# New order of the lead-in of a conditioned transformer block: first two groups' leftover features in fp32, two groups normalised on GpSimd, the gates' products ahead of the units

**Profiler page.** The page is one execution under the profiler, slowest core; times in us unless marked ns, Lnnn a source line. Parts: engine busy times, 40 slices in busy tenths (PEclk is TensorE's granted clock), DMA queues, the critical chain, the costliest instruction groups (busy, mean ns, idle before and its releaser), DMA issues.

```text
span 154.1 us, 4975 instructions
## 1 busy us (share of the span) xinstructions
PE 145.9 (95%) x1941; PEld 116.5 (76%) x1941; DVE 98.8 (64%) x290; ACT 91.6 (59%) x215; POOL 82.6 (54%) x238
## 2 busy tenths in 40 slices
PE   7988798999999999999999999999999999999992
PEld 2666566687877778788878887776799889888882
DVE  6579899478698698898788888863263443111102
ACT  3057975477888585496477568558942652562240
POOL 7107741744685973682780883647658777412110
PEclk9999999999999999999999999999999999999999
DMA  2892350004720049100100000000000111110111
GB/s 72 245 268 56 96 189 4 22 16 137 195 79 18 19 98 210 34 7 4 28 5 4 24 7 0 6 0 4 0 0 4 40 40 38 43 38 0 38 38 38
DMA packets 11832, 8.35 MB, mean 54 GB/s; under 512 B 1097, under 2 KB 11138, under 8 KB 11810
## 3 DMA queue, kind: packets, MB, share of 16 engines
q1 hardware_dynamic: 11810, 8.05, 19.6%
HBM read 6.23 MB, written 1.20 MB: 48 GB/s over the span
## 4 chain that ended last, share of the span: by engine, by line
PE 78%; DVE 12%; issue 2%; ACT 2%; DMA 2%; SPq 2%; ACTq 0%; DVEq 0%
PE upper L1224 13%; PE upper L926 9%; PE lower L917 8%; PE upper L907 7%; PE lower L977 6%; PE upper L898 6%; PE upper L977 5%; PE upper L867 3%; DVE nm L725 3%; PE upper L933 2%; PE lower L954 2%; DVE nm L731 2%; DMA k<-kt 2%; PE lower L943 2%; PE upper L910 2%
## 5 line engine op out<-in xcount | busy, mean ns | idle before, releaser
L506 ACT ACTIVATE ex<-lower 128x1024 f32<-128x1024 f32 x32 | 31.0, 1020 | 23.0 <-PE lower L917 23.0
L725 DVE TENSOR_REDUCE nm<-upper 128x4 f32<-128x512 f32 x32 | 20.6, 685 | 6.6 <-PE upper L910 6.6
L1224 PE MATMUL upper<-w,hg 128*128 128x144 f32 (+2 forms) x160 | 21.3, 286 | 0.0
L1224 PEld LDWEIGHTS upper<-w,hg 128*128 128x128 f32 (+2 forms) x160 | 20.2, 189 | 0.6
L731 DVE TENSOR_REDUCE nm<-upper 128x8 f32<-128x1024 f32 x16 | 19.4, 1215 | 0.0
L556 ACT ACTIVATE hg<-lower 128x256 f32<-128x256 f32 (+1 forms) x21 | 7.9, 382 | 16.9 <-PE lower L978 16.7
L926 PE MATMUL upper<-ex,vp 128*32 128x128 f32 x512 | 17.3, 276 | 0.4 <-DVE nm L725 0.4
L372 POOL TENSOR_TENSOR km<-kt,few 128x768 f32<-128x768 f32 x6 | 8.8, 1468 | 15.2 <-ACT kt L528 15.2
L907 PE MATMUL upper<-km,qt 32*128 32x384 f32 x128 | 14.8, 531 | 1.1 <-DVE qa L739 0.6
L835 DVE TENSOR_TENSOR fr<-upper,gates 128x144 f32<-128x144 f32 x16 | 4.7, 305 | 16.3 <-PE upper L1224 16.2
L926 PEld LDWEIGHTS upper<-ex,vp 128*32 128x32 f32 x512 | 13.0, 109 | 2.6 <-issue 0.9
(11 more groups left out here) (161 smaller groups left out, 337.0 us busy)
## 6 DMA issues: line engine op xcount, KB each, us to landing
gates<-gate_d SPq DMA_DIRECT2D x1, 1152.0 KB, 7.4
out_x<-yo SPq DMA_DIRECT2D x7, 144.0 KB, 1.9
gates<-gate_d SPq DMA_DIRECT2D x1, 864.0 KB, 6.3
xs<-in_x SPq DMA_DIRECT2D x4, 144.0 KB, 2.6
xs<-in_x SPq DMA_DIRECT2D x2, 288.0 KB, 5.7
bl<-left_d SPq DMA_DIRECT2D x1, 512.0 KB, 4.9
qt<-kt SPq DMA_DIRECT2D x6, 64.0 KB
k<-kt SPq DMA_DIRECT2D x24, 9.0 KB
```

The costliest lines, as they stand in the source:

```text
L506: nc.scalar.activation(ex[:, b % 2, 2 * i:2 * i + 2, :], lower[:, 2 * i:2 * i + 2, :], ACT.Exp, scale=SCALE).then_inc(ex_ready, 1)
L725: nc.vector.tensor_reduce(nm[:, r, TILE * j + MROW:TILE * j + MROW + 4], bank(4 + j).rearrange("p (h m) -> p h m", h=4), AX.X, ALU.max, ne ...
L1224: mm = nc.tensor.matmul(bank(6 + b)[:, 0:D], hg[0:n, g % 2, c, b * N:(b + 1) * N], w2[0:n, c, :], start=(c == 0), stop=(c == NCH - 1))
```

**Starting point.**

| what | value |
|---|---|
| time, median of 3 runs | 155.75 us (154.97 to 156.51) |
| the profiled execution's own time | 156.13 us |
| its span | 154.1 us |
| TensorE (PE) busy | 145.9 us, 95% |
| VectorE (DVE) busy | 98.8 us, 64% |
| ScalarE (ACT) busy | 91.6 us, 59% |
| GpSimd (POOL) busy | 82.6 us, 54% |
| chain that ended last | PE 78%, DVE 12%, issue 2%, ACT 2%, DMA 2% |

**Computes.**

```python
B, N, D, H = 16, 128, 144, 16        # x: (16, 128, 144), t_emb: (16, 144)
ada = silu(t_emb) @ w_ada + b_ada
shift_a, scale_a, gate_a, shift_f, scale_f, gate_f = split(ada, 6, axis=-1)
x = x + gate_a[:, None, :] * attn(modulate(ln(x), shift_a, scale_a), w_qkv, b_qkv, w_proj, b_proj)
h = modulate(ln(x), shift_f, scale_f)          # ln(x) * (1 + scale) + shift
h = gelu(h @ w_fc1 + b_fc1, approximate=True) @ w_fc2 + b_fc2
out = x + gate_f[:, None, :] * h
# attn: softmax(q k^T / sqrt(9)) v per head, then the projection
```

**Modification.**

- The leftover shift and scale come to all partitions by DMA alone, in two halves (`bl[0]`, `bl[1]`); `ones`, `spread` and `bl_first` are gone. Group 1 is treated as group 0 was: its 16 leftover features are modulated in fp32 (`left_first`, on ScalarE) and multiplied by `wf`, with no `left_parts(1)`.
- GpSimd normalises groups 1 and 2, multiplies the condition by its sigmoid, clears `wf`, and clears `vp` ahead of its smaller memsets; it writes the ones of `vp`, as VectorE did before. The memset of the row of `hg` stands at VectorE's start.
- Batches 0 and 1 get their statistics, normalisation and transposition one by one. TensorE transposes batch 0 between its twelve fillers (there before too) and the condition's product. Two fillers behind the transposition are gone.
- The first weights of the condition are loaded from ScalarE's queue. The masks (`few`) and the rest of `wa` stand earlier in the queue.
- The product for the gates, and the one for the second shift and scale, move out of units 0 and 1 to before and behind the first `turn_maxima`.
- Batch 0 gets keys first, then queries, then the fourth heads' chunk (`C_B`); before, the latter came first. `weight_casts` and `weight_adds` are reordered.

```diff
+            def left_rows_out(f):
+                sp.wait_ge(rows_ready, 2 * f + 2)
+                sp.dma_start(left_d[f], left_r[:, 2 * f * LEFT:2 * (f + 1) * LEFT]).then_inc(left_out[f], 16)
+
+            def left_rows_in(f):
+                src = left_d[f]
+                sp.wait_ge(left_out[f], 16)
+                sp.dma_start(bl[f][:, :, :], bass.AP(tensor=src.tensor, offset=src.offset,
+                             ap=[[0, P], [1, B * 2 * LEFT]])).then_inc(bl_in[f], 16)
...
             sp.dma_start(cs[:, :, :], cond).then_inc(cond_in, 16)
             x_load(0)
-            sp.dma_start(wa[:, :, 0:2 * D], w_ada[:, :, 0:2 * D]).then_inc(wa_in[0], 16)
             sp.dma_start(wm[:, C_K:C_Q], w_main[:, C_K:C_Q]).then_inc(wk_in, 16)
+            sp.wait_ge(wf_zero, 1)
             sp.dma_start(wf[0:2 * LEFT, :], w_few).then_inc(wf_in, 16)
+            sp.dma_start(few[:, :], masks).then_inc(few_in, 16)
             sp.dma_start(wm[:, C_Q:C_P], w_main[:, C_Q:C_P]).then_inc(wqv_in, 16)
             x_load(1)
-            sp.dma_start(few[:, :], masks).then_inc(few_in, 16)
+            sp.dma_start(wa[:, :, 2 * D:6 * D], w_ada[:, :, 2 * D:6 * D]).then_inc(wa_in[1], 16)
             x_load(2)
             left_rows_load(0, 0, C_P)
-            sp.dma_start(wa[:, :, 2 * D:6 * D], w_ada[:, :, 2 * D:6 * D]).then_inc(wa_in[1], 16)
             x_load(3)
+            left_rows_out(0)
             x_load(4)
             x_load(5)
             left_rows_load(1, C_P, C_F)
+            left_rows_in(0)
             sp.dma_start(wm[:, C_P:C_F], w_main[:, C_P:C_F]).then_inc(wp_in, 16)
 
-            sp.wait_ge(rows_ready, 4)
-            sp.dma_start(left_d, left_r[:, :]).then_inc(left_out, 16)
-            sp.wait_ge(left_out, 16)
-            sp.dma_start(bl[:, :, :], bass.AP(tensor=left_d.tensor, offset=left_d.offset,
-                         ap=[[0, P], [1, B * 4 * LEFT]])).then_inc(bl_in, 16)
+            left_rows_out(1)
+            sp.wait_ge(gates_copied, 1)
+            sp.dma_start(gate_d, gate_r[:, :]).then_inc(gate_out, 16)
             left_rows_load(2, C_F, WCOLS)
+            left_rows_in(1)
...
+            nc.gpsimd.memset(wf[:, :], 0.0).then_inc(wf_zero, 1)
             nc.gpsimd.memset(ident[:, :], 0.0).then_inc(ident_zero, 1)
...
+            nc.gpsimd.memset(vp[:, :, :].rearrange("p r w -> p (r w)"), 0.0).then_inc(slots_set, 1)
+            pool.wait_ge(silu_step, 2)
+            nc.gpsimd.tensor_tensor(ct[:, 0, :], cs[:, 0, :], ce[:, 0, :], ALU.mult).then_inc(silu_ready, 1)
+            nc.gpsimd.tensor_tensor(ct[0:CBIAS, 1, :], cs[0:CBIAS, 1, :], ce[0:CBIAS, 1, :], ALU.mult).then_inc(silu_ready, 1)
+            pool.wait_ge(ones_set, 1)
+            for b in range(GB):
+                pool.wait_ge(ve_first, b + 1)
+                nc.gpsimd.tensor_tensor(rs[:, b:b + 1], ve[:, b:b + 1], mhalf[:, 0:1], ALU.pow).then_inc(rs_first, 1)
             nc.gpsimd.memset(zeros[:, :], 0.0).then_inc(ones_set, 1)
             nc.gpsimd.memset(epsilon[:, :], EPS).then_inc(ones_set, 1)
             nc.gpsimd.memset(lt[:, :, :, SPLIT_ROWS:LROWS], 1.0).then_inc(ones_set, 1)
             nc.gpsimd.memset(alt[:, :, SPLIT_ROWS:LROWS], 1.0).then_inc(ones_set, 1)
             nc.gpsimd.memset(nm[:, :, :].rearrange("p r w -> p (r w)"), 0.0).then_inc(ones_set, 1)
-            nc.gpsimd.memset(vp[:, :, :].rearrange("p r w -> p (r w)"), 0.0).then_inc(slots_set, 1)
+            pool.wait_ge(slots_set, 1)
+            for r in range(VRING):
+                nc.gpsimd.memset(slots(r)[:, :, :, HD], 1.0).then_inc(slots_set, 1)
             pool.wait_ge(ones_set, 6)
+
+            def normalise_first(g):
+                for b in range(g * GB, (g + 1) * GB):
+                    pool.wait_ge(rs_ready, g)
+                    ins = nc.gpsimd.tensor_scalar(xn[:, g, b % GB, :], xs[:, b, :], mv[:, b, 0:1], rs[:, b:b + 1],
+                                                  ALU.subtract, ALU.mult)
+                ins.then_inc(xn_ready, 1)
...
-            rstd(0)
             rstd(1)
-            pool.wait_ge(first_ready, 1)
-            left_parts(1)
+            normalise_first(1)
+            weight_adds(0)
+            weight_adds(1)
             rstd(2)
-            for step in range(4):
-                weight_adds(step)
+            normalise_first(2)
+            pool.wait_ge(bl_in[0], 16)
             left_parts(2)
+            weight_adds(2)
+            weight_adds(3)
...
+            act.dma_start(wa[:, :, 0:2 * D], w_ada[:, :, 0:2 * D]).then_inc(wa_in[0], 16)
             act.wait_ge(cond_in, 16)
             nc.scalar.activation(ce[:, :], cs[:, :], ACT.Exp, scale=-1.0).then_inc(silu_exp, 1)
 
-
             act.wait_ge(ada_done, 1)
-            nc.scalar.activation(mod[:, 1, :], bank(3)[:, 0:B], ACT.Copy, bias=1.0).then_inc(mod_ready, 1)
-            nc.scalar.activation(modl[:, 1, :], bank(3)[0:LEFT, B:2 * B], ACT.Copy, bias=1.0).then_inc(mod_ready, 1)
+            for q in range(2):
+                nc.scalar.activation(mod[:, q, :], bank(2 + q)[:, 0:B], ACT.Copy, bias=float(q)).then_inc(mod_ready, 1)
+            for q in range(2):
+                nc.scalar.activation(modl[:, q, :], bank(2 + q)[0:LEFT, B:2 * B], ACT.Copy, bias=float(q)).then_inc(mod_ready, 1)
...
+            def modulate_first(b, src):
+                act.wait_ge((xt_first, xt_done)[b], 1)
+                nc.scalar.activation(ht[:, 0, tok(b)], src, ACT.Identity, bias=mod[:, 0, b:b + 1],
+                                     scale=mod[:, 1, b:b + 1]).then_inc(ht_ready, 1)
+
+            def left_first(G, src):
+                for b in range(G * GB, (G + 1) * GB):
+                    nc.scalar.activation(hlf[0:LEFT, b * N:(b + 1) * N], src[:, tok(b)], ACT.Identity,
+                                         bias=modl[:, 0, b:b + 1], scale=modl[:, 1, b:b + 1]).then_inc(hlf_ready, 1)
...
-            left_rows_copy(0, bank(0)[0:B])
             act.wait_ge(mod_ready, 4)
+            modulate_first(0, bank(1)[:, 0:N])
+            left_rows_copy(0, bank(0)[0:B, 448:448 + 2 * LEFT])
+            modulate_first(1, bank(2)[:, 0:N])
             act.wait_ge(few_in, 16)
-            modulate(0, bank(1))
             first_copies(0, bank(6)[:, 0:N], bank(7)[:, 0:N])
-            act.wait_ge(spread_done, 1)
-            nc.scalar.activation(bl_first[:, :, :].rearrange("p b w -> p (b w)"), bank(0)[:, 0:FIRST * 2 * LEFT],
-                                 ACT.Copy).then_inc(first_ready, 1)
             weight_casts(0)
             weight_casts(1)
-            first_copies(1, bank(3)[:, 0:N], bank(3)[:, N:2 * N])
-            left_rows_copy(1, bank(0)[0:B, P:P + 2 * LEFT])
+            first_copies(1, bank(3)[:, 0:N], bank(0)[:, 0:N])
+            act.wait_ge(gates_done, 1)
+            nc.scalar.activation(gate_r[:, :], bank(0)[0:B, N:N + 2 * D], ACT.Copy).then_inc(gates_copied, 1)
+            left_rows_copy(1, bank(0)[0:B, 416:416 + 2 * LEFT])
             modulate(1, bank(1))
-            left_copy(1)
+            act.wait_ge(hlf_zero, 2)
+            left_first(1, bank(2)[0:LEFT, 0:GT])
+            act.wait_ge(f1_mod_done, 1)
+            for q in range(2):
+                nc.scalar.activation(mod[:, 2 + q, :], bank(3)[:, 3 * N + q * B:3 * N + (q + 1) * B], ACT.Copy,
+                                     bias=float(q)).then_inc(mod_ready, 1)
             weight_casts(2)
-            weight_casts(3)
             exponents(0)
+            queries_copy(1)
             keys_copy(1)
-            queries_copy(1)
             modulate(2, bank(1))
             left_copy(2)
+            weight_casts(3)
+            act.wait_ge(mod_ready, 6)
...
-            nc.vector.memset(ones[:, :], 1.0).then_inc(set_by_dve, 1)
             nc.vector.memset(hlf[:, :], 0.0).then_inc(hlf_zero, 1)
             dve.wait_ge(hlf_zero, 1)
-            nc.vector.memset(hlf[0:2 * LEFT, :], 1.0).then_inc(set_by_dve, 1)
-            nc.vector.memset(wf[2 * LEFT:P // 2, :], 0.0).then_inc(set_by_dve, 1)
-            nc.vector.memset(wf[P // 2:P, :], 0.0).then_inc(set_by_dve, 1)
...
+            dve.wait_ge(x_in[0], 16)
+            for b in range(GB):
+                nc.vector.bn_stats(st[:, b, :], xs[:, b, :]).then_inc(stat_step, 1)
+                dve.wait_ge(stat_step, b + 1)
+                nc.vector.bn_aggr(mv[:, b, :], st[:, b, :]).then_inc(mv_ready, 1)
+                dve.wait_ge(mv_ready, b + 1)
+                nc.vector.tensor_scalar(ve[:, b:b + 1], mv[:, b, 1:2], EPS, None, ALU.add).then_inc(ve_first, 1)
...
+                dve.wait_ge(rs_first, b + 1)
+                nc.vector.tensor_scalar(xn[:, 0, b, :], xs[:, b, :], mv[:, b, 0:1], rs[:, b:b + 1],
+                                        ALU.subtract, ALU.mult).then_inc((xn_first, xn_ready)[b], 1)
+            dve.wait_ge(hlf_zero, 2)
             dve.wait_ge(mod_ready, 4)
-            dve.wait_ge(xt_done, 1)
             for b in range(GB):
```

(163 more changed lines are left out.)

73 lines of the change are left out of this document (17 added, 56 removed).

**Predicted.** A VectorE-then-TensorE chain to about 24.7 us, then TensorE almost without a gap, was taken as the bound; 3.8 us removed less 1.5 given back left 2.3 net, so 153.4 us, between 151.7 and 155.6.

**Effect.** New time over old: 1.007, so slower.

The kernel did not get faster. Its median rose from 155.51 us to 159.05 us (156.05 to 161.44, 17 timed runs of each kernel). Every ratio in this text compares only executions within 1.5% of the fastest of their kernel, which here are those with a mean granted TensorE clock of 0.986 or more. The ratio of the changed kernel to the one before is 1.007, 95% interval 1.0038 to 1.0102.

| mean granted clock | executions | time, us |
|---|---|---|
| 0.998 to 1.0 | 4 | 156.05 to 156.57 |
| 0.989 | 3 | 157.09 to 157.59 |
| 0.976 to 0.978 | 7 | 159.03 to 159.53 |
| 0.966 to 0.968 | 3 | 159.78 to 160.47 |
| 0.957 | 1 | 161.44 |

The account below looks back on a forecast made before the run.

Parts of the forecast that it names:

- second normalisation out, last fp32 chunk in: Lead-in: VectorE's 0.72 us normalisation leaves the chain for GpSimd; group 2's last fp32 leftover chunk gives 0.4 us back.
- gates' product and a memset out: TensorE-paced units: removing the gates' condition product gains 1.07 us; moving one gelu row's memset to the start gains 0.48.
- second product out: TensorE-paced units: moving the product for the second shift and scale away gains 0.92 us, called certain where it stood.
- VectorE's wait for TensorE in unit 0: VectorE idled 1.63 us awaiting a transposition behind the first product, so TensorE paced that unit and both products were certain gains.
- counting three chunks: Second group's leftover product becomes two fp32 passes, costing some 0.4 us in each of three chunks, only the last unhidden.
- 0.5 us for the delayed scores: Lead-in: the second product, run before batch 1's scores, delays them by up to 0.92 us; counted as 0.5 back.
- the lost first normalisation: Lead-in: the first maxima's transposition waits for ScalarE's copies until about 15.7 us, largely losing the 0.59 us gain; 0.6 back.
- The gain from moving the second pair of normalisations: Lead-in: the second of two VectorE normalisations, 0.72 us, leaves the chain by going to GpSimd.
- The way to a longer time that the prediction named: If VectorE paced units 0 and 1 and all new lead-in waits added up: about 157.4 us; slower by over 1% had 0.09.

**Why the prediction was wrong.**

A time of 153.4 us was predicted, between 151.7 and 155.6, 1.5% faster. The median came out at 159.05 us, 3.5 us above the kernel before, and by the executions that kept a clock near full 0.7% above it (ratio 1.007). Two things failed, of about equal size: the clock was left out, which cost some 2.7 us, and the sum of gains and costs was wrong even at full clock, by another 2.7 us.

**Main cause of the slower median: TensorE's clock, which the prediction left out.** The change gives TensorE less to do at the start: right behind the twelve dummy products (fillers) it waits for batch 0's normalisation, and two later fillers are gone. In the profiled execution it idled 0.89 us and then made products with only 16 columns; from about 8 to 18 us the granted clock was 0.50, that is 1.2 GHz, where the kernel before had 1.00. One fp32 product of the same form took 0.64 us in place of 0.39. With the idle time filled again (sixteen fillers at the start and the two put back, nothing else changed) the median fell to 156.65 us, 0.79 above the kernel before in place of 3.54, and the profiled execution was 3.54 us ahead by the scores of batch 1. The Trainium skill, "TensorE: Matmul & The Clock Gate", section "What's actually happening", says that the throttled state is the default and that activity releases the throttle. The trace agrees as far as it goes: the clock fell between 8 and 8.5 us, behind the idle time and the thin products, and rose between 18 and 18.5 us, when TensorE had not been idle since 13.16. The prediction names neither the missing fillers nor the new wait, and gave the clock no term and no share of the range.

**At full clock the lead-in and units 0 and 1 lost 0.41 us, where 2.3 us were to be gained.** Full clock means the kernel with the idle time filled. The terms of the forecast, put to the stretch in which each stood, beside what the starts of the first scores give:

| stretch | forecast, us | measured, us |
|---|---|---|
| up to the scores of batch 0 | 0 | +0.76 |
| batch 0 to 1 | +0.5 | +0.91 |
| batch 1 to 2 (second normalisation out, last fp32 chunk in) | -0.3 | +0.17 |
| batch 2 to 3, unit 0 (gates' product and a memset out) | -1.55 | -1.42 |
| batch 3 to 4, unit 1 (second product out) | -0.92 | -0.01 |
| sum | -2.3 | +0.41 |

**Unit 1: the 0.92 us product was counted as a gain and gave 0.01.** The forecast took VectorE's wait for TensorE in unit 0 as a sign that TensorE paces the units, and carried it over to unit 1. There a chain on GpSimd ended last once the product was gone: mask of the keys, weights, then the left parts that TensorE transposes (chain after; the rows are the same in the kernel with the idle time filled, 3.5 us earlier).

```profile
32.09 0.61 ACT kt L569
32.76 1.47 POOL km L400
34.23 0.41 POOL wlr L370
34.65 0.26 POOL alt L408
...
36.30 0.36 POOL lt L389
...
37.38 0.26 POOL lt L395
37.64 0.04 issue
37.69 0.32 PE lower L922 x2
```

TensorE is not in this chain for 5.6 us (32.07 to 37.69). Before the change GpSimd took as long, 27.77 to 32.75 us, but TensorE, with both products still in units 0 and 1, came to the left parts only at 33.95, 1.20 us after they were done. Without the products it takes them 0.05 us after they are done, 4.68 us after the unit's first scores in place of 4.91. The 0.23 us won went to a second cost: group 1's leftover product for the values is fp32 too (0.41 us for 0.23), which the forecast, counting three chunks, left out. Timeline of TensorE, first before, then with the idle time filled:

```profile
33.95 0.28 PE L893 MATMUL lower<-ident_b,lt 128*99 128x128 bf16 x2
34.71 0.23 PE L955 MATMUL lower<-wl,hl 99*128 99x144 bf16 x1
...
34.14 0.32 PE L922 MATMUL lower<-ident_b,lt 128*99 128x128 bf16 x2
34.94 0.41 PE L986 MATMUL lower<-wf,hlf 128*128 128x144 f32 x2
```

Put back into unit 1, the product cost 0.18 us there. Unit 0 went as forecast: 1.42 us for the product's 1.07 and the memset's 0.48.

**The part up to the first scores was taken as unchanged; it is 0.76 us longer at full clock** (11.91 us for 11.15). The condition's product stands behind the transposition of batch 0, which needs that batch's load (landed at 4.58 us), statistics, root on GpSimd (0.58 us) and normalisation; it started at 6.82 us in place of 5.98. With this order turned back, and the two later fillers in place, the median was 155.70 us beside 156.14 for the kernel before (ratio 0.9967, 0.9943 to 0.9992); the two fillers without the order gave 157.24 beside 155.86. The traces of these two kernels differ by 0.48 us at the first scores. Against the kernel before in each session the medians differ by 1.8 us. Some 0.8 of it is left when only executions with a clock of 0.997 or more are compared (five of ten of the one, median 156.19, and all twelve of the other); the rest, 1.0 us, goes with the clock that the other five had lost. So this order costs twice, by its own delay and by the idle time in which the clock can fall. Another part lies in the order of batch 0's three chunks: 2.49 us from the first of them to the scores, for 2.16 before, read from the traces and not tested by itself.

**"Given back: 0.5 us for the delayed scores" was too small, and the 0.6 us for the lost first normalisation was about right.** The stretch from the scores of batch 0 to those of batch 1 grew by 0.91 us (4.84 to 5.75). 0.77 of it is the second product, between the first transposition of maxima and the scores (1.03 us for 0.26). The other 0.14 is the transposition itself, which waits for ScalarE's copies of the gates, as forecast; nothing of the first normalisation's gain is left.

**The gain from moving the second pair of normalisations was lost to the engine that got them, and to a second path as long.** GpSimd needs 0.85 us for one batch, VectorE 0.35; the pair stands in the chain for 1.70 us, where VectorE's had 0.72. Yet normalising on VectorE again did not help by itself (6.13 us for 6.12 from batch 1 to 2), nor did moving the second product back by itself (7.11 us for 7.15 from the first transposition of maxima to the scores of batch 2). Both together shortened that stretch to 6.66 us, and then TensorE's three fp32 chunks and VectorE's copies of the last one ended last. The Trainium skill, "GPSIMD Engine Reference", section 3.1, puts an add of two tensors of 2048 fp32 elements on GpSimd at 1.96 times VectorE's time; for this subtract and multiply of 144 elements with one scalar each the traces have 2.4 times.

At batch 4 the profiled kernel with the idle time filled is 0.41 us behind, at batch 8 only 0.04 (57.92 for 57.88), for the greater part because in the profiled execution of the kernel before the scores of batch 8 waited 0.26 us for a DMA, and here they did not. The profiled execution of the kernel before took 156.13 us, itself 0.6 above its median. So two traces don't settle how the 0.41 us become the 0.7% (1.1 us) of the ratio. The way to a longer time that the prediction named, VectorE pacing units 0 and 1, did not occur: in unit 0 VectorE still waited 0.80 us for TensorE.

**What to carry to other kernels.**

When a change touches the first microseconds of TensorE's work, list every stretch in which it idles or does only thin products, and price the clock beside the waits: here some 1 us of new idleness cost 2.4 us or more of the median, and fourteen of eighteen executions had a lowered clock, so a single fast profile would have hidden it. Work taken out of a stage is worth its time only if no other engine's chain ends within that time; measure the next path first. And an operation that waits for a long chain (load, statistics, root, normalisation) should not stand in an engine's program ahead of one that is ready: turning this one order back was worth 0.5 us in the traces and 1.5 us in the medians, where the clock counts too.

**What the runs showed of the hardware.**

The clock column does not tell all. It read 1.00 over the first five microseconds in every profile, yet twelve equal fillers took 4.05, 4.57, 5.09 and 5.29 us in different kernels' executions, and sixteen took 5.04, 5.63, 6.42 and 6.50; single records were 634 ns early and 379 ns late. So the fillers' own length varies by over 1 us from one execution to another. Where the sixteen took 6.42 and 6.50 us, batch 0's transposition started 0.7 to 0.8 us later than where they took 5.04. Nor does one gap decide: an execution with 1.47 us of idleness ahead of the first transposition kept a clock of 0.999 (with the two later fillers in place), another with 0.89 us fell to half for 10 us (without them). Which activity is enough was not measured.
